# Attention with a quantised linear layer: the weight quantisation started earlier in the instruction order

**Trace summary.** One profiled execution on the slowest core, in us unless ns is written; L12 is line 12 of the kernel. 1 busy time (PEld: TensorE's weight loads), 2 busy tenths in 40 slices (PEclk: granted clock), 3 DMA queues, 4 the chain that ended last, 5 costly groups with the idle time before them and its releaser, 6 DMA issues.

```text
span 603.4 us, 8359 instructions; the slowest of 8 cores (596.0 to 603.4 us)
## 1 busy us (share of the span) xinstructions
PE 498.3 (83%) x2704; PEld 241.5 (40%) x2704; DVE 217.9 (36%) x438; ACT 186.8 (31%) x385; POOL 75.8 (13%) x87
## 2 busy tenths in 40 slices
PE   4993965597009699999999999989989999999994
PEld 1342332344004354444454545444444444544442
DVE  3046326353296542521434353530443132231301
ACT  3014244333054440440141424244142423313230
POOL 6100400000300002210412110100010102001000
PEclk9996899599557799999999999999999999999999
DMA  8984995402000222401232212110100101010000
GB/s 122 147 194 140 285 225 146 111 1 70 4 1 1 71 71 99 162 19 52 109 120 106 105 71 71 70 72 1 61 10 10 62 2 70 1 71 1 2 36 35
DMA packets 15416, 45.33 MB, mean 75 GB/s; under 512 B 1760, under 2 KB 3936, under 8 KB 15376
## 3 DMA queue, kind: packets, MB, share of 16 engines
q0 software_dynamic: 10480, 27.46, 17.8%
q1 hardware_dynamic: 4896, 17.34, 9.0%
HBM read 42.83 MB, written 8.39 MB: 85 GB/s over the span
## 4 chain that ended last, share of the span: by engine, by line
PE 65%; DVE 12%; issue 8%; DMA 6%; ACT 6%; POOL 2%; DVEq 0%; ACTq 0%; POOLq 0%
PE bank L412 17%; PE bank L380 16%; PE bank L439 9%; PE bank L367 7%; PE bank L431 7%; DMA xn<-wk 3%; DMA scr_h<-gcol 3%; DVE xn L556 2%; PE bank L345 2%; PE bank L330 2%; PE bank L398 2%; DVE negm L566 2%; DVE bst L536 2%; ACT xnT L473 2%; DVE weff L639 1%
## 5 line engine op out<-in xcount | busy, mean ns | idle before, releaser
L380 PE MATMUL bank<-xnT,qT 128*128 128x512 bf16 (+1 forms) x576 | 133.1, 375 | 4.3 <-ACT xnT L473 4.3
L412 PE MATMUL bank<-xn,ptb 128*128 128x512 bf16 x544 | 131.7, 385 | 4.6 <-ACT ptb L501 4.6
L488 ACT ACTIVATE pr<-bank,negm 128x512 bf16<-128x512 f32 (+1 forms) x72 | 47.8, 663 | 215.6 <-DVE negm L566 210.3
L566 DVE TENSOR_REDUCE negm<-bank 128x1 f32<-128x512 f32 (+1 forms) x72 | 47.6, 661 | 150.2 <-PE bank L380 106.3
L380 PEld LDWEIGHTS bank<-xnT,qT 128*128 128x128 bf16 x576 | 55.8, 99 | 63.2 <-issue 10.0
L345 PE MATMUL bank<-identb_s,xn 128*128 128x128 bf16 x256 | 23.6, 246 | 60.5 <-DVE xn L556 49.9
L412 PEld LDWEIGHTS bank<-xn,ptb 128*128 128x128 bf16 x544 | 50.7, 99 | 56.5 <-issue 10.0
L367 PE MATMUL bank<-xnT,m_sb 128*128 128x512 bf16 x256 | 58.0, 386 | 3.7 <-ACT qT L478 2.5
L431 PE MATMUL bank<-weff,xnT 128*128 128x512 bf16 x256 | 59.5, 379 | 1.9 <-ACT qT L478 1.9
L345 PEld LDWEIGHTS bank<-identb_s,xn 128*128 128x128 bf16 x256 | 19.0, 110 | 69.7 <-issue 67.0
L501 ACT CAST ptb<-bank 128x512 bf16<-128x512 f32 (+1 forms) x72 | 39.8, 553 | 20.4 <-PE bank L398 20.4
(11 more groups left out here) (65 smaller groups left out, 338.6 us busy)
## 6 DMA issues: line engine op xcount, KB each, us to landing
xs<-xall SPq DMA_DIRECT2D x24, 512.0 KB, 4.3
xr<-xown POOLq DMA_DIRECT2D x16, 512.0 KB, 3.6
out<-xr POOLq DMA_DIRECT2D x16, 512.0 KB, 2.9
xnT<-xall SPq DMA_DIRECT2D x8, 512.0 KB, 7.8
xnT<-wker POOLq DMA_DIRECT2D x6, 512.0 KB, 9.4
xn<-wq POOLq DMA_DIRECT2D x8, 256.0 KB, 13.4
wv_sb<-wvT POOLq DMA_DIRECT2D x2, 1024.0 KB, 27.7
xn<-wk POOLq DMA_DIRECT2D x8, 128.0 KB, 13.9
```

The source lines that it names most:

```text
L380: mm = t.matmul(ps_s[n % 2][:, 0:w], qT[:, cc * 512 + (p % 4) * 128:cc * 512 + (p % 4 + 1) * 128], tokens_T[:, b, cc, 0:w], start=(cc == 0 ...
L412: mm = t.matmul(ps_px[h][:, :], ptb[n % 2][:, k * 128:(k + 1) * 128], xn[:, L * C + h * 512:L * C + (h + 1) * 512], start=(L == 0), stop=( ...
L488: s.activation(out=pr[n % 8][:, 0:w], in_=ps_s[n % 2][:, 0:w], func=AF.Exp, bias=negm[p % 2][:, b:b + 1], scale=1.0, accum_out=lsum[p % 2] ...
L566: v.reduce_max(negm[p % 2][:, b:b + 1], ps_s[n % 2][:, 0:w], axis=AX.X, negate=True).then_inc(v_mx, 1)
```

**Timings so far.**

- median of 3 runs: 603.95 us (602.29 to 604.9)
- profiled execution: 605.28 us
- its slowest core, span: 603.4 us (cores: 596.0 to 603.4)
- TensorE matmul busy: 498.3 us (83%)
- VectorE busy: 217.9 us (36%)
- ScalarE busy: 186.8 us (31%)
- GpSimd busy: 75.8 us (13%)

**Task.**

```python
# x: (4, 4096, 1024); Wq, Wk, Wv, kernel: (1024, 1024); a: (1024, 16); b: (16, 1024)
xn = layernorm(x)                                    # eps 1e-5, no affine part
q, k, v = xn @ Wq, xn @ Wk, xn @ Wv
attn = softmax(causal(q @ k.T / 32)) @ v             # over all 1024 channels, one head
scale = max(abs(kernel)) / 7
w = clip(round(kernel / scale), -8, 7) * scale       # simulated int4
return x + attn + (xn @ w + bias + (xn @ a) @ b)
```

**Patch.**

`sc` of blocks 0 to 3 moves behind `dg` of own tile 1 and that of blocks 4 to 7, with `gs`, behind `dg` of own tile 2. The two DMAs of the trip go from GpSimd's queue to ScalarE's: `gs` issues the first, a new unit `gr`, behind `dg` of own tile 3, waits for it and issues the second. Six of the 16 quantisation steps (`qa` 0 to 3, `qd` 0 and 1) move ahead of `q 1 1`. In the loop over own tiles `ln` of a pair comes ahead of the chunk's four quantisation steps.

```diff
     yield "x", 0, 0
     yield "dg", 1, 0
+    for i in range(4):
+        yield "sc", i, 0
     yield "xt", 7, 0
...
     yield "x", 1, 0
     yield "dg", 2, 0
+    for i in range(4, 8):
+        yield "sc", i, 0
+    yield "gs", 0, 0
     yield "al", 3, 0
     for u in (4, 5):
         yield "ln", u, 0
...
     yield "dg", 3, 0
-    for i in range(4):
-        yield "sc", i, 0
+    yield "gr", 0, 0
     yield "q", 1, 0
     yield "pt", 2, 0
     yield "ln", 6, 0
     yield "nm", 6, 0
-    for i in range(4, 8):
-        yield "sc", i, 0
-    yield "q", 1, 1
-    yield "gs", 0, 0
-    yield "xt", 12, 0
-    yield "xt", 13, 0
     quant = [("qa", 0), ("qa", 1)]
     for i in range(2, NCH):
         quant += [("qd", i - 2), ("qa", i)]
     quant += [("qd", 6), ("qd", 7)]
+    for kind, i in quant[:6]:
+        yield kind, i, 0
+    del quant[:6]
+    yield "q", 1, 1
+    yield "xt", 12, 0
+    yield "xt", 13, 0
     for p in range(4, NQ):
...
             if b < m:
                 yield "x", p - 1, b
+            if u is not None and b == 0:
+                yield "ln", u, 0
             for kind, i in quant[:4]:
                 yield kind, i, 0
             del quant[:4]
-            if u is not None and b == 0:
-                yield "ln", u, 0
             if u is not None and b == 1:
...
+            elif kind == "gs":
+                s.wait_ge(v_gm, 1)
+                s.dma_start(out=scr_h[:, :], in_=gcol[:, 8:9]).then_inc(d_gc, 16)
+            elif kind == "gr":
+                s.wait_ge(d_gc, 16)
+                s.dma_start(out=grow, in_=scr_h.rearrange("p o -> o p").broadcast_to(
+                    [128, 128])).then_inc(d_gr, 16)
...
         rest_in(1)
-        g.wait_ge(v_gm, 1)
-        g.dma_start(out=scr_h[:, :], in_=gcol[:, 8:9]).then_inc(d_gc, 16)
-        g.wait_ge(d_gc, 16)
-        g.dma_start(out=grow, in_=scr_h.rearrange("p o -> o p").broadcast_to(
-            [128, 128])).then_inc(d_gr, 16)
         add_bias(0)
```

**Outcome.** New time over old: 0.9953, so close to no change.

The changed kernel takes 602.11 us (median of 19 runs) beside 604.9 us of the kernel before; the ratio is 0.9953 with a 95% interval of 0.9942 to 0.9965, so it is 0.47% or 2.8 us faster. The profiled execution took 600.42 us; its slowest core, core 2, has a span of 598.5 us. Ratios here, and microseconds worked out from them, leave disturbed runs out; medians don't.

What follows compares the result with a forecast made beforehand. From 98 to 205 us TensorE was taken to wait for VectorE, and VectorE for the maximum's trip through DRAM. Terms +1.7 - 5.1 - 3 = -6.4 us gave 597.5 us, between 590 and 606.

Steps and rivals of the forecast that it cites:

- Nothing waits for the trip any more: 98 to 205 us: the maximum's DRAM trip, 20.5 us of the chain, starts some 35 us earlier, so nothing waits.
- The scans ahead of the statistics: At TensorE's wait at 103.24 us: the second four scans (4.60 us) and about 1 us of the first cost +5.5 us.
- The six steps ahead of the query projection's second half: Before that half: 9.5 us with the scale's operations; TensorE stalls about 13 us, VectorE then waits about 12 us.
- The restart of TensorE at 178.14 us: The transpose of 178.14 us comes at about 180, 1.5 to 2 us later; counted as +1.7 us.
- 8 us are won behind it: Behind the restart: two quantisation steps (2.6 us) follow instead of eight (about 10.7 us), saving 5.1 and 3 us.
- the wait of 5.13 us: TensorE's idle time before 201.43 us goes, and with it the slow restart behind it, about 3 us.
- The rest of the kernel follows TensorE: Behind the stretch ending at 205 us: the remaining kernel follows TensorE, so the sum of -6.4 us carries through.
- The sum: Whole kernel: +1.7 - 5.1 - 3 = -6.4 us, giving 597.5 us.

Runs made afterwards that it cites:

- the second series of the changed kernel: The changed kernel with nothing altered, run once more as the base on the experiments' chip: 604.12 us, ratio to the kernel before 0.9953.

**Why the prediction was right in direction and more than twice too large.**

The main cause of the measured outcome: the new order takes the maximum's trip through DRAM off the chain and is worth 7.2 us where GpSimd's bias additions are left out of both kernels (ratio of the two 0.988; medians 595.49 and 603.25 us), but these additions block VectorE's operations in more and worse places than before, and 2.8 us are left. The additions cost the kernel before 0.66%, 4 us, and the changed kernel 1.4%, 8 us. The prediction was 597.5 us, 6.4 us faster; the measured gain, 0.47%, lies within 0.5%, to which it gave a chance of 0.17.

- *Nothing waits for the trip any more.* Right. Its two DMAs were 15.82 and 4.71 us of the chain; now the row is there some 10 us before VectorE asks for it, and DMA's share of the chain falls from 6% to 1%.
- *The scans ahead of the statistics cost TensorE 5.5 us at the transpose that started at 103.24 us.* Right in kind, off in size. In the mean that transpose comes 3.9 us later on six cores (107.5 instead of 103.6 us; the wait there is 6.5 to 8 us instead of 3.32), but at 110.41 and 112.76 us on the two whose diagonal operations were held by the additions, with waits of 10.71 and 12.04 us.
- *The six steps ahead of the query projection's second half hold ScalarE's evictions, TensorE stalls for about 13 us, and VectorE then waits about 12 us for scores.* Right: 13.54 us on core 2, 13.54 or 13.55 on all others, and 12.64 us on VectorE. With the six steps put behind the projection the wait was 1.46 us, TensorE restarted 10 us earlier in the mean of the cores, and the kernel took 593.61 us (ratio to the kernel before 0.9762 instead of 0.9953). So about half of the trip's 20.5 us was spent again at this place.
- *The restart of TensorE at 178.14 us comes 1.7 us later, and 8 us are won behind it.* The restart came 3.0 us later in the mean of the cores, and 9.4 us were won behind it: the wait of 5.13 us is gone, and the transposes there took 0.61 us instead of 1.01, at a granted clock of 1.00 (199 to 203 us, core 2) instead of 0.51 (200 to 203 us, core 5, before). The two errors cancel: 6.4 us are won when the linear layer starts, the number predicted, and that it is met so exactly is luck.
- *The rest of the kernel follows TensorE.* This is the step that failed. It took the stretch behind 205 us as unchanged and put at nothing what GpSimd's additions do to VectorE once the trip is gone from GpSimd's queue. But 2.3 of the 6.4 us are lost behind the start of the linear layer, 1.6 of them between the results of own tiles 8 and 11, in three places where a bias addition of 2.35 us meets a normalisation of VectorE and can make TensorE wait about 1.8 us. The rest can't be put down to the additions: 0.3 us between tiles 7 and 8 is there in the new order without them too (34.15 instead of 33.87 us), and the time behind the last tile's result, some 0.4 us longer, varies from core to core between about 12.0 and 14.1 us, with the additions and without; why was not found. With the 14 later additions left out the changed kernel was 6.7 us faster by the ratios (597.48 against 604.12 us on one chip); in the two profiles the three places account for 4.5 us of that in the mean of the cores.
- *The sum is that of one core.* Its terms were read from one core, but the time is that of the slowest of eight. Whether a meeting falls on TensorE's wait is a toss on each core; the first two additions, which used to run while VectorE idled for the trip, are now such a toss too (up to 4.3 us more on two cores of one profile, six of another). Holding them back until the maximum had returned brought the ratio from 0.9953 to 0.9903. So the cores drift apart: in the second series of the changed kernel the mean of the eight spans is 4.9 us below that of the kernel before on the same chip (597.1 against 602.1 us), the longest span only 2.7 (601.8 against 604.5). It lay 4.7 us above the mean there, and 2.9 with the first two additions held back.

The toss has a simple form in the traces. At the three later places the normalisation starts 3.7 to 3.9 us after the store of the finished rows is issued. The addition starts when that store and the load behind it have landed, 3.5 to 4.5 us after the same issue. So some tenths of a microsecond in two DMAs decide between 0 and 1.8 us. What decides is sharp in the records: in all 120 meetings of the five profiles with these additions, TensorE lost some 1.8 us when the addition started at most 0.09 us after the normalisation, and lost nothing when it started 0.10 us or more after it; then only the normalisation's second half was held. In the four profiles of the new order with all additions (the changed kernel twice, with the first two additions held back, and with the six steps behind the projection) 81 of 96 meetings fell the long way, before the change 14 of 24. Why the DMAs land earlier more often in the new order was not settled.

That VectorE stands still and doesn't merely slow down is what the Trainium skill has on the page "SBUF — State Buffer", section "Who interferes with whom": VectorE in its two-port modes and GpSimd share a pair of ports, whoever comes first keeps it for the whole instruction, and the other is fully blocked; a `tensor_reduce` never contends. This case agrees: the diagonal pair ended within 0.05 us of the additions (4.49 instead of 0.41 us), and the scans, which are such reductions, kept their 1.2 us beside an addition. That the blocked operations here run in those modes is not shown by a run.

**What to carry to other kernels.**

Before an instruction is taken out of an engine's queue, look at what stands behind it there: it will start earlier, and what it then collides with belongs in the sum. Where a small operation's time in the trace has grown tenfold, as here from 0.41 to 4.49 us, look for what on another engine ended with it: it may have been blocked. And where the time is that of the slowest of eight cores, a delay that strikes only some cores by chance takes more from the gain than its mean shows.

**What was not expected of the hardware.**

A column of 128 four-byte values took between 7.2 and 16.5 us to land in DRAM from ScalarE's queue and 6.6 to 15.8 us from GpSimd's, while the 64 KB row came back from ScalarE's queue in 2.8 to 4.1 us and from GpSimd's in 4.2 to 12.4 us (all from the two main profiles). On GpSimd's queue one of the two was always long, the store on four cores and the row on the other four, and together they took 18.4 to 20.5 us. The small store isn't the cheap half of the trip: from ScalarE's queue it was the longer of the two on every core. And the winner of a meeting isn't strictly the one that starts first in the records: an addition that started up to 0.09 us after a normalisation still held all of it.
